# A Mamba layer's B rows broadcast by fp32 products of the uncut rows instead of bf16 parts

## The chip, the cores and the metric

The kernel runs on the 8 cores of one Trainium2 chip, one part of the batch per core (512 tokens), with the same program on each and no exchange between them. The metric is the device time of the slowest core, in microseconds (us). Each core has a matrix engine (TensorE, PE in the profile, with its weight loads as PEld), VectorE (DVE), ScalarE (ACT), GpSimd (POOL) and SyncE (SP), which here issues the transfers.

## The reference

Four layers run one after the other, each a sum of a sequence part and a feed-forward part. The change is in the last. Its sequence part is a Mamba block run in both directions, and its feed-forward part a mixture of 8 experts of which each token uses one:

```python
x_dbl = xc @ W_x.T
dt, Bm, Cm = jnp.split(x_dbl, [DT_RANK, DT_RANK + D_STATE], axis=-1)
dt = jax.nn.softplus(dt @ W_dt.T + b_dt)
A = -jnp.exp(A_log)
def step(h, inp):
    dt_t, u_t, B_t, C_t = inp
    h = h * jnp.exp(dt_t[:, :, None] * A) + (dt_t * u_t)[:, :, None] * B_t[:, None, :]
    y = jnp.einsum('bdn,bn->bd', h, C_t)
    return (h, y)
...
y = ys.transpose(1, 0, 2) + xc * Dp
y = y * jax.nn.silu(z)
return y @ W_out.T
```

D_STATE is 16, DT_RANK 8, the inner width 256, the model width 128. The whole is `x + 0.5 * (y_fwd + y_bwd)`, and the mixture is added to that.

## The kernel before

Channels lie on the 128 partitions and T = 512 time steps in the free dimension, so an inner tensor of 256 channels is 128 x 2 x 512. `layer3` writes one program per engine by hand. First comes a projection part: the norm, in and z products, the convolution, the 40 rows `rows[i]` (B in partitions 0 to 15, C in 16 to 31, dt in 32 to 39), the softplus input. Then comes the loop of `StateSpace`, NU = 32 units: for each direction i (forward, then backward) and each of the 16 states n, one unit u = 16 i + n:

- TensorE (`tensor_fold`) broadcasts row n of B over 128 partitions into PSUM bank u % 2. It waits until the dBu of unit u - 2 has been read from that bank (`dbu_out`).
- VectorE multiplies dt x by it (dBu, L2352, 128 x 1024) and runs two scans (L2359), one for each half of the channels.
- ScalarE makes exp(dt A) ahead of time, two activations for each unit (L2283), up to DEEP = 6 units ahead.
- GpSimd multiplies both halves by the broadcast row of C (L2429, L2434) and adds the first half into y (L2441). SyncE loads the row of C for each unit, 4 ahead. A scan may overwrite its buffer of three units before only when GpSimd is done with it (RING = 3).
- TensorE adds the second half into y in PSUM, three units later (SUM_LAG = 3), L2172.

The experts of `Top1Mixture` are interleaved by `take_turns`, one step after each unit. For each pair of experts 8 steps: two with the first products of one expert each (L2521, 4 products of 512 columns), four with half of the second products of one expert (L2529, 2 products each), two empty. The first pair begins after unit 2. ScalarE does the Gelu of a pair (L2554) in one piece after its unit 5, 13, 21, 29; VectorE evacuates an expert's output with the mask (L2589) after units 5, 7, 13, 15, 21, 23, 29, 31; GpSimd adds it to x after that (L2602). The second products of an expert wait until the output of the one before is evacuated (`y_out`).

How the broadcast is done: fp32 rows are cut into three bf16 parts that sum to them, laid on 96 partitions as `bc[i]`, and one bf16 product with `fold` (a 0/1 matrix with a one for row n of each part) sums and spreads them. Units 0 and 1 (WIDE = 2) don't use the parts: they multiply the uncut rows in fp32 by a column of the identity, over 32 partitions (L2121). The parts of the forward rows are made on GpSimd (`gpsimd_split`, 7 operations, L2409 to L2413) ahead of its other inputs. Those of the backward rows are made in the loop, with TensorE (`tensor_split`: an fp32 product and a bf16 one into one bank, L2111 and L2112, in units 8 and 9) and ScalarE (`scalar_part`: three copies with a cast, L2253, in units 8, 11 and 12). `tensor_split` uses bank 6, in which the experts' outputs also gather, and therefore waits at unit 8 until two of these are evacuated (`mix_read`).

After the last unit VectorE gates the backward y (L2339), TensorE multiplies it by W_out (L2177), and VectorE adds it to x (L2377), which is stored.

Of the kernel before, what the change touches and what calls it, by code (L numbers as in the profile page):

```python
# [1970 lines left out]
class StateSpace:  # L1971
# [10 lines left out]
    PARTS = 3  # L1982
# [6 lines left out]
    WIDE = 2  # L1989
    BACK_LINEAR, BACK_SPLIT, BACK_CURVED = 1, 9, 10  # L1990
    BACK_XW = 13

    def __init__(self, k, s, banks, pair, norm):
# [3 lines left out]
        self.bc = [sb(f"bc{d}", [self.PARTS * self.BC, T], BF16) for d in self.DIRS]  # L1997
# [28 lines left out]
        self.conv_bank, self.rest_bank = banks[1], banks[6]  # L2026
# [79 lines left out]
    def tensor_split(self, pe, parts):  # L2106

        pe.wait_ge(self.minus_out, 1)
        pe.wait_ge(self.parts[1], parts)
        rest, left = self.rest_bank[0:self.BC, :], parts * self.BC  # L2110
        pe.matmul(rest, self.k.w("ident")[0:self.BC, 0:self.BC], self.rows[1][0:self.BC, :], start=True, stop=False)  # L2111
        pe.matmul(rest, self.minus[0:left, :], self.bc[1][0:left, :], start=False, stop=True).then_inc(self.split_in, 1)  # L2112

    def tensor_fold(self, pe, u):

        i, n = divmod(u, N_STATE)
        bank = self.banks[u % 2]
        if u >= 2:
            pe.wait_ge(self.dbu_out, u - 1)
        if u < self.WIDE:  # L2120
            ins = pe.matmul(bank, self.k.w("ident")[0:self.BC, n:n + 1].broadcast_to([self.BC, P]), self.rows[0][0:self.BC, :],  # L2121
                            start=True, stop=True)
        else:
            pe.wait_ge(self.split_out, i + 1)
            ins = pe.matmul(bank, self.k.fold[:, n:n + 1].broadcast_to([self.PARTS * self.BC, P]), self.bc[i][:, :],  # L2125
                            start=True, stop=True)
        ins.then_inc(self.b_in, 1)

    def tensor(self, pe):
# [3 lines left out]
        for u in range(self.NU + self.SUM_LAG):  # L2133
# [122 lines left out]
    def scalar(self, act):  # L2256

        w = self.k.w
        for u in range(self.NU):
# [11 lines left out]
            if u == self.BACK_SPLIT - 1:  # L2271
                self.scalar_part(act, 0)
# [574 lines left out]
```

## Time and profile before

| | |
|---|---|
| Median of 3 runs | 676.68 us (675.53 to 678.66) |
| The profiled execution, own time | 674.67 us |
| Its span, slowest core (core 0) | 672.9 us; the cores 668.4 to 672.9 |
| Granted TensorE clock, mean of the span | 0.88 to 0.89 on all cores |
| Busy in the span: TensorE, VectorE | 554.2 us (82%), 490.8 us (73%) |
| Busy in the span: ScalarE, GpSimd | 339.6 us (50%), 286.6 us (43%) |
| Loop of layer 3 (first dBu to last sum) | 521.6 to 664.8 us |

Times in the trace count from the start of the span. "Busy" is the union of an engine's instructions. A timeline merges adjacent instructions of one kind: "x2" is two of them, its time runs from the start of the first to the end of the last; an fp32 product shows as two matmul records (two passes). A matmul's recorded duration is longer than the distance to the start of the next one, since they are pipelined; that distance is called its slot here. "[1.41 <-PE s_banks L2125]" is idle time of the engine ahead of the instruction and what ended it. The granted clock is 1.00 at 2.4 GHz and 0.50 at 1.2 GHz.

### The profile page before, as it was taken

The numbers are of one execution on the slowest core, as the hardware profiler recorded it, in microseconds if no ns is written. First come the engines' busy times: TensorE is split into PE (matmuls) and PEld (weight loads), VectorE is DVE, ScalarE is ACT, GpSimd is POOL, SyncE is SP. The second block draws the span as 40 slices with busy tenths as digits, with TensorE's granted clock in tenths as the row PEclk, the third lists the DMA queues.
The fourth block names the chain that finished last, engine by engine and source line by source line (L and its number), as shares of the span: only waits on it lengthen the run. The fifth ranks groups of instructions, "written<-read, shape, count | busy, mean of one in ns | idle before, by whom it ended". The sixth has DMA issues, their size and how long they took to land. (4 is left out here: it accounts for less than half of the span.)

```text
span 672.9 us, 6787 instructions; the slowest of 8 cores (668.4 to 672.9 us)
## 1 busy us (share of the span) xinstructions
PE 554.2 (82%) x1738; PEld 255.9 (38%) x1749; DVE 490.8 (73%) x967; ACT 339.6 (50%) x709; POOL 286.6 (43%) x280
## 2 busy tenths in 40 slices
PE   3878788797987886779999997996579788886966
PEld 2435343333543433254444444333353232332322
DVE  3898796657768976447777642886946788899995
ACT  0446688565567995132232221654216886736430
POOL 0462244324954544000000000330023979898995
PEclk9997697878987988968999996998679896989889
DMA  8950002221232123150212000000042223331110
GB/s 247 349 180 0 1 8 41 54 48 33 40 62 48 39 48 64 25 173 0 95 47 94 0 0 1 0 0 1 0 125 89 78 83 91 71 109 63 58 53 17
DMA packets 43430, 42.70 MB, mean 63 GB/s; under 512 B 35800, under 2 KB 36064, under 8 KB 42624
## 3 DMA queue, kind: packets, MB, share of 16 engines
q1 hardware_dynamic: 43392, 42.26, 23.1%
q8 instruction: 15, 0.25, 0.2%
q14 instruction: 23, 0.19, 0.1%
HBM read 33.53 MB, written 0.34 MB: 50 GB/s over the span
## 5 line engine op out<-in xcount | busy, mean ns | idle before, releaser
L2359 DVE TENSOR_TENSOR_SCAN s_ss_st<-s_ss_da,s_banks 128x512 f32<-128x512 f32 x64 | 74.6, 1207 | 1.1
L643 POOL TENSOR_SCALAR s_exps<-s_exps,s_inv 128x512 bf16<-128x512 bf16 x64 | 45.3, 715 | 62.2 <-DVE s_inv L713 62.2
L955 POOL TENSOR_TENSOR s_loc_work<-s_loc_work,s_loc_tot 128x384 f32<-128x384 f32 x32 | 28.0, 874 | 47.6 <-DVE s_loc_tot L1089 47.6
L696 DVE TENSOR_SCALAR_CACHE_REDUCE s_scores<-s_att_s 128x512 bf16<-128x512 f32 x64 | 43.5, 680 | 5.4 <-PE s_att_s L588 5.3
L2529 PE MATMUL s_banks<-s_hid,s_experts 128*128 128x512 f32 x64 | 34.6, 666 | 15.3 <-DVE s_norm_cen L2589 15.3
L2429 POOL TENSOR_TENSOR s_ss_hc<-s_ss_st,s_ss_cs 128x512 f32<-128x512 f32 x32 | 40.8, 1275 | 11.7 <-DVE s_ss_st L2359 11.6
L268 POOL TENSOR_TENSOR s_sc_n_rstd<-s_sc_n_var,held_pack 128x4 f32<-128x4 f32 x3 | 3.0, 1008 | 99.6 <-DVE s_sc_n_var L262 99.6
L619 ACT ACTIVATE s_exps<-s_scores 128x512 bf16<-128x512 bf16 x64 | 39.8, 622 | 6.7 <-DVE s_scores L699 6.6
L2434 POOL TENSOR_TENSOR s_ss_hc<-s_ss_st,s_ss_cs 128x512 f32<-128x512 f32 x31 | 40.6, 1308 | 0.0
L1489 DVE TENSOR_TENSOR s_hid<-s_gate,s_u_ps 128x512 f32<-128x512 f32 x32 | 22.0, 686 | 24.3 <-PE s_u_ps L1408 20.1
L629 ACT ACTIVATE s_junk_act<-s_exps 128x512 bf16<-128x512 bf16 x64 | 39.5, 618 | 0.1
L2172 PE MATMUL s_banks<-s_ss_hc,held_pack 128*128 128x512 f32 x64 | 36.1, 649 | 0.4 <-POOL s_ss_hc L2434 0.4
L1435 ACT ACTIVATE s_gate<-s_g_ps 128x512 f32<-128x512 f32 x32 | 18.4, 595 | 35.5 <-PE s_g_ps L1376 32.0
L2521 PE MATMUL s_banks<-xn,s_experts 128*128 128x512 f32 x64 | 32.9, 647 | 2.9 <-ACT s_hid L2554 2.0
L1376 PE MATMUL s_g_ps<-xn,s_experts 128*128 128x512 f32 x64 | 35.1, 635 | 0.0
L1408 PE MATMUL s_u_ps<-s_weighted_x,s_experts 128*128 128x512 f32 x64 | 33.6, 608 | 0.8 <-DVE s_weighted_x L1482 0.8
L588 PE MATMUL s_att_s<-s_att_k,s_att_q 64*128 64x512 bf16 x64 | 25.6, 424 | 10.0 <-DVE s_scores L696 6.2
L945 POOL TENSOR_TENSOR s_loc_rn<-s_loc_ss,held_pack 128x8 f32<-128x8 f32 x16 | 27.6, 1725 | 11.8 <-DVE s_loc_ss L1040 11.8
L611 ACT ACTIVATE s_rot<-s_att_s 128x512 bf16<-128x512 f32 x32 | 17.3, 595 | 28.6 <-PE s_att_s L549 21.4
L2554 ACT ACTIVATE s_hid<-s_banks,held_pack 128x512 f32<-128x512 f32 x32 | 21.9, 687 | 18.7 <-PE s_banks L2521 18.6
L999 ACT ACTIVATE s_loc_work<-s_loc_work,s_loc_nm 128x192 f32<-128x192 f32 x64 | 28.4, 448 | 2.4 <-DVE s_loc_nm L1085 2.3
L2352 DVE TENSOR_TENSOR s_banks<-s_ss_xcf,s_banks 128x1024 f32<-128x1024 f32 x16 | 19.6, 1227 | 13.3 <-PE s_banks L2125 12.4
(462 smaller groups left out, 1356.7 us busy)
## 6 DMA issues: line engine op xcount, KB each, us to landing
s_ss_cs<-held_c SPq DMA_DIRECT2D x32, 256.0 KB, 4.7
s_experts<-in_moe SPq DMA_DIRECT2D x8, 768.0 KB, 4.4
held_pack<-in_pack SPq DMA_DIRECT2D x1, 4947.5 KB, 40.6
s_experts<-in_moe SPq DMA_DIRECT2D x8, 512.0 KB, 6.4
held_pack_early<-in_pack_early SPq DMA_DIRECT2D x1, 3050.0 KB, 26.8
held_pack_early<-in_pack_early SPq DMA_DIRECT2D x1, 1357.0 KB, 9.1
held_packb<-in_packb SPq DMA_DIRECT2D x1, 1320.2 KB, 14.5
held_pack_early<-in_pack_early SPq DMA_DIRECT2D x1, 1024.0 KB, 17.1
```

Of the source, the lines that this page charges most:

```text
L619: act.activation(self.ex[:, u % self.EXPS, :], self.sc[:, u % self.SCORES, :], ACT.Exp).then_inc(self.e_ready, 1)
L629: act.activation(self.junk_act[:, :], self.ex[:, u % self.EXPS, :], ACT.Copy, accum_out=self.stat(self.tot, u)).then_inc(self.summed_act, 1)
L643: pool.tensor_scalar(row, row, self.stat(self.inv, u), 1.0, ALU.mult, ALU.mult).then_inc(self.scaled, 1)
L696: dve.tensor_scalar(row, self.s_ps[u % 2][:, :], 1.0, MASKED, ALU.mult, ALU.max, accum_out=top).then_inc(self.s_copied, 1)
L1376: pe.matmul(self.g_ps[m % 2][:, :], self.ring[:, e % self.SLOTS, n * P:(n + 1) * P], self.k.xn[:, :], start=True, stop=True).then_inc(self ...
L1408: pe.matmul(self.u_ps[m % 2][:, :], self.ring[:, e % S, DFF + n * P:DFF + (n + 1) * P], self.xs[:, e, :], start=True, stop=True).then_inc( ...
L2172: pe.matmul(y, w("ident"), self.hc[:, j % self.HCS, 1, :], start=False, stop=(n == N_STATE - 1)).then_inc(self.ysum, 1)
L2359: dve.tensor_tensor_scan(self.st[:, r, c, way], self.da[:, u % self.DEEP, c, way], self.dbu[:, c, way], 0.0, ALU.mult, ALU.add).then_inc(s ...
L2429: pool.tensor_tensor(self.hc[:, h, 0, :], self.st[:, r, 0, :], row, ALU.mult).then_inc(self.hc0_out, 1)
L2434: pool.tensor_tensor(self.hc[:, h, 1, :], self.st[:, r, 1, :], row, ALU.mult).then_inc(self.hc1_out, 1)
L2521: pe.matmul(self.h_ps[m % 2], self.ring[:, e % S, n * P:(n + 1) * P], k.xn[:, :], start=True, stop=True).then_inc(self.h_in, 1)
L2529: ins = pe.matmul(self.y_ps, self.ring[:, e % S, DFF + c * P:DFF + (c + 1) * P], self.hid[:, e % self.PAIR, c, :], start=(c == 0), stop=(c ...
```

## The change

All 32 folds are done as units 0 and 1 were: an fp32 product of `rows[i][0:32]` with a column of the identity, for which only `rows_out[i]` is awaited. The parts go, with all that makes them: `gpsimd_split`, `tensor_split`, `scalar_part`, the constant `minus`, the buffers `bc`, the wait `mix_read`, and the semaphores. Nothing is moved.

```diff
-    def tensor_split(self, pe, parts):
-        pe.wait_ge(self.minus_out, 1)
-        pe.wait_ge(self.parts[1], parts)
-        rest, left = self.rest_bank[0:self.BC, :], parts * self.BC
-        pe.matmul(rest, self.k.w("ident")[0:self.BC, 0:self.BC], self.rows[1][0:self.BC, :], start=True, stop=False)
-        pe.matmul(rest, self.minus[0:left, :], self.bc[1][0:left, :], start=False, stop=True).then_inc(self.split_in, 1)
-
     def tensor_fold(self, pe, u):
         i, n = divmod(u, N_STATE)
         bank = self.banks[u % 2]
         if u >= 2:
             pe.wait_ge(self.dbu_out, u - 1)
-        if u < self.WIDE:
-            ins = pe.matmul(bank, self.k.w("ident")[0:self.BC, n:n + 1].broadcast_to([self.BC, P]), self.rows[0][0:self.BC, :],
-                            start=True, stop=True)
-        else:
-            pe.wait_ge(self.split_out, i + 1)
-            ins = pe.matmul(bank, self.k.fold[:, n:n + 1].broadcast_to([self.PARTS * self.BC, P]), self.bc[i][:, :],
-                            start=True, stop=True)
+        pe.wait_ge(self.rows_out[i], 1)
+        ins = pe.matmul(bank, self.k.w("ident")[0:self.BC, n:n + 1].broadcast_to([self.BC, P]), self.rows[i][0:self.BC, :],
+                        start=True, stop=True)
         ins.then_inc(self.b_in, 1)
...
-            if u == self.BACK_SPLIT - 1:
-                pe.wait_ge(self.mix_read, 2)
-            if u in (self.BACK_SPLIT - 1, self.BACK_SPLIT):
-                self.tensor_split(pe, u - self.BACK_SPLIT + 2)
...
-    def scalar_part(self, act, part):
-        if part == 0:
-            act.wait_ge(self.rows_out[1], 1)
-            src = self.rows[1][0:self.BC, :]
-        else:
-            act.wait_ge(self.split_in, part)
-            src = self.rest_bank[0:self.BC, :]
-        ins = act.activation(self.bc[1][part * self.BC:(part + 1) * self.BC, :], src, ACT.Copy)
-        ins.then_inc(self.parts[1] if part < self.PARTS - 1 else self.split_out, 1)
...
-            if u == self.BACK_SPLIT - 1:
-                self.scalar_part(act, 0)
-            if u == self.BACK_CURVED + 1:
-                self.scalar_part(act, 1)
-            if u == self.BACK_CURVED + 2:
-                self.scalar_part(act, 2)
...
-        pool.tensor_scalar(self.minus[:, :], self.k.fold[0:2 * self.BC, :], -1.0, 1.0, ALU.mult, ALU.mult).then_inc(self.minus_out, 1)
...
-    def gpsimd_split(self, pool):
-        done = Chain(pool, self.pool_done)
-        bc, BC = self.bc[0], self.BC
-        pool.wait_ge(self.rows_out[0], 1)
-        left = self.rows[0][0:BC, :]
-        for j in range(self.PARTS - 1):
-            done(pool.tensor_copy(bc[j * BC:(j + 1) * BC, :], left))
-            done(pool.tensor_copy(self.part, bc[j * BC:(j + 1) * BC, :]))
-            done(pool.tensor_tensor(self.rest, left, self.part, ALU.subtract))
-            left = self.rest
-        pool.tensor_copy(bc[2 * BC:3 * BC, :], self.rest).then_inc(self.split_out, 1)
-        pool.wait_ge(self.split_out, 1)
...
                 ssm.gpsimd_inputs(pool, 0)
-                ssm.gpsimd_split(pool)
                 ssm.gpsimd_inputs(pool, 1)
```

## Rows read from the trace of the kernel before

**Rows 1.** Head of the page.

```profile
span 672.9 us, 6787 instructions; the slowest of 8 cores (668.4 to 672.9 us)
```

**Rows 2.** Timeline of GpSimd: start, us, line, out<-in, count, [idle before <-releaser].

```profile
653.29 1.29 POOL L2429 TENSOR_TENSOR s_ss_hc<-s_ss_st,s_ss_cs 128x512 f32<-128x512 f32 x1
...
656.96 1.29 POOL L2602 TENSOR_TENSOR x<-x,s_norm_cen 128x512 f32<-128x512 f32 x1
```

**Rows 3.** Timeline of VectorE, late in the loop, same columns.

```profile
646.41 1.23 DVE L2352 TENSOR_TENSOR s_banks<-s_ss_xcb,s_banks 128x1024 f32<-128x1024 f32 x1
...
650.14 1.23 DVE L2352 TENSOR_TENSOR s_banks<-s_ss_xcb,s_banks 128x1024 f32<-128x1024 f32 x1
...
654.29 1.22 DVE L2352 TENSOR_TENSOR s_banks<-s_ss_xcb,s_banks 128x1024 f32<-128x1024 f32 x1
```

**Rows 4.** Waits, 510 to 673 us: us in all, times, longest.

```profile
DVE s_banks L2352 <- PE s_banks L2125: 14.0, 8, 4.5
...
POOL s_ss_hc L2429 <- DVE s_ss_st L2359: 11.6, 6, 3.1
```

**Rows 5.** Timeline of TensorE at full clock, units 3 to 4.

```profile
539.41 3.78 PE L2521 MATMUL s_banks<-xn,s_experts 128*128 128x512 f32 x8
543.03 0.38 PE L2125 MATMUL s_banks<-s_ss_bcf,fold 96*128 96x512 bf16 x1
543.25 1.02 PE L2172 MATMUL s_banks<-s_ss_hc,held_pack 128*128 128x512 f32 x2
544.11 1.88 PE L2529 MATMUL s_banks<-s_hid,s_experts 128*128 128x512 f32 x4
```

**Rows 6.** Stretches: busy us (count) of PE, PEld, DVE, ACT, POOL; then granted clock, DMA.

```profile
556.00:569.00 13.00, 10.19 (x15) 2.47 (x14) 10.34 (x10) 7.47 (x11) 13.00 (x12) 0.62 0.39 99
640.00:650.00 10.00, 9.28 (x23) 3.46 (x21) 9.63 (x9) 6.21 (x9) 10.00 (x9) 1.00 0.21 62
```

**Rows 7.** Timeline of TensorE: products over few rows and their neighbours.

```profile
517.58 1.02 PE L2083 MATMUL s_banks<-s_ss_rowsf,s_ss_dt_wf 8*128 8x512 f32 x2
518.53 1.16 PE L349 MATMUL s_banks<-held_pack,s_pair_rstd_outer 128*128 128x128 f32 x8
519.62 1.91 PE L2075 MATMUL s_banks<-s_ss_xcb,s_ss_row_wb 128*40 128x512 f32 x4
521.46 1.12 PE L2121 MATMUL s_banks<-s_ss_rowsf,held_pack 32*128 32x512 f32 x2
```

**Rows 8.** Timeline of TensorE: the split of the backward rows, half clock.

```profile
559.40 1.91 PE L2111 MATMUL s_banks<-s_ss_rowsb,held_pack 32*32 32x512 f32 x2 [2.81 <-DVE s_norm_sq L2589]
561.11 0.63 PE L2112 MATMUL s_banks<-s_ss_bcb,s_ss_minus 32*32 32x512 bf16 x1
561.66 2.08 PE L2172 MATMUL s_banks<-s_ss_hc,held_pack 128*128 128x512 f32 x2
563.53 0.63 PE L2125 MATMUL s_banks<-s_ss_bcf,fold 96*128 96x512 bf16 x1
```

**Rows 9.** Timeline of VectorE: waits for the folds of units 3, 9, 12.

```profile
537.16 1.23 DVE L2352 TENSOR_TENSOR s_banks<-s_ss_xcf,s_banks 128x1024 f32<-128x1024 f32 x1 [4.53 <-PE s_banks L2125]
...
564.26 1.23 DVE L2352 TENSOR_TENSOR s_banks<-s_ss_xcf,s_banks 128x1024 f32<-128x1024 f32 x1 [1.41 <-PE s_banks L2125]
...
578.80 1.23 DVE L2352 TENSOR_TENSOR s_banks<-s_ss_xcf,s_banks 128x1024 f32<-128x1024 f32 x1 [1.10 <-PE s_banks L2125]
```

**Rows 10.** Timeline of TensorE: the fold of unit 3.

```profile
536.43 0.63 PE L2125 MATMUL s_banks<-s_ss_bcf,fold 96*128 96x512 bf16 x1
```

**Rows 11.** Timeline of VectorE: a gate, core 0, then core 3.

```profile
603.77 3.82 DVE L2339 TENSOR_TENSOR s_ss_ysf<-s_ss_ysf,s_ss_zf 128x512 f32<-128x512 f32 x1
...
603.53 1.06 DVE L2339 TENSOR_TENSOR s_ss_ysf<-s_ss_ysf,s_ss_zf 128x512 f32<-128x512 f32 x1
```

**Rows 12.** Timeline of TensorE: after the evacuation of expert 4.

```profile
623.08 3.75 PE L2529 MATMUL s_banks<-s_hid,s_experts 128*128 128x512 f32 x4 [5.52 <-DVE s_norm_cen L2589]
626.62 0.63 PE L2125 MATMUL s_banks<-s_ss_bcb,fold 96*128 96x512 bf16 x1
```

More of the change, by code:

```diff
@@ L1981 @@
     BC = 2 * N_STATE
-    PARTS = 3
     RING = 3
@@ L1988 @@
     BACK_ROWS = 8
-    WIDE = 2
-    BACK_LINEAR, BACK_SPLIT, BACK_CURVED = 1, 9, 10
+    BACK_LINEAR, BACK_CURVED = 1, 10
     BACK_XW = 13
@@ L1996, in __init__ @@
         self.z, self.xc, self.dt, self.ys = ([sb(f"{n}{d}", [P, CI, T]) for d in self.DIRS] for n in ("z", "xc", "dt", "ys"))
-        self.bc = [sb(f"bc{d}", [self.PARTS * self.BC, T], BF16) for d in self.DIRS]
         self.xp = [sb(f"xp{d}", [P, CI, self.PAD + T + self.PAD]) for d in self.DIRS]
@@ L2012, in __init__ @@
         self.c_rows = [s.sem(f"ss_c_rows{i}") for i in range(self.ROWS_C)]
-        (self.padded, self.turned_w, self.moved_w, self.taps_out, self.minus_out, self.in_in, self.in_out, self.z_in, self.z_out,
-         self.z_curved, self.conv_out, self.conv_pe, self.xc_out, self.rows_in, self.split_in, self.split_out, self.dt_in, self.b_in, self.da_out,
+        (self.padded, self.turned_w, self.moved_w, self.taps_out, self.in_in, self.in_out, self.z_in, self.z_out,
+         self.z_curved, self.conv_out, self.conv_pe, self.xc_out, self.rows_in, self.dt_in, self.b_in, self.da_out,
          self.dbu_out, self.st_out, self.hc0_out, self.hc1_out, self.hc_last, self.sum_out, self.ysum, self.gated, self.o_in,
          self.act_done, self.dve_done) = (s.sem(f"ss_{n}") for n in (
-             "padded", "turned_w", "moved_w", "taps_out", "minus_out", "in_in", "in_out", "z_in", "z_out", "z_curved", "conv_out",
-             "conv_pe", "xc_out", "rows_in", "split_in", "split_out", "dt_in", "b_in", "da_out", "dbu_out", "st_out", "hc0_out", "hc1_out", "hc_last",
+             "padded", "turned_w", "moved_w", "taps_out", "in_in", "in_out", "z_in", "z_out", "z_curved", "conv_out",
+             "conv_pe", "xc_out", "rows_in", "dt_in", "b_in", "da_out", "dbu_out", "st_out", "hc0_out", "hc1_out", "hc_last",
              "sum_out", "ysum", "gated", "o_in", "act_done", "dve_done"))
-        self.rows_out, self.dt_out, self.xw_out, self.parts = ([s.sem(f"ss_{n}{d}") for d in self.DIRS]
-                                                               for n in ("rows_out", "dt_out", "xw_out", "parts"))
-        self.dt_read, self.ys_out, self.pool_done, self.x_summed = (s.sem(f"ss_{n}") for n in ("dt_read", "ys_out", "pool_done", "x_summed"))
+        self.rows_out, self.dt_out, self.xw_out = ([s.sem(f"ss_{n}{d}") for d in self.DIRS]
+                                                               for n in ("rows_out", "dt_out", "xw_out"))
+        self.dt_read, self.ys_out, self.x_summed = (s.sem(f"ss_{n}") for n in ("dt_read", "ys_out", "x_summed"))
         self.x_banks = ((banks[0], banks[1]), (banks[4], banks[5]))
@@ L2025, in __init__ @@
         self.dt_banks = ((banks[2], banks[3]), (banks[5], banks[4]))
-        self.conv_bank, self.rest_bank = banks[1], banks[6]
+        self.conv_bank = banks[1]
     def sync_hold(self, sp, i):
@@ L2617, in layer3 @@
         mix = Top1Mixture(k, s, banks[4:6], banks[6], banks[5], banks[3], buffers, hidden)
-        ssm.mix_read = mix.y_out
         with nc.Block() as block:
```

2 lines of the change are left out of this document (removed).

## The prediction

> **What bounds the kernel now.** I began with the head of the page: the profiled execution spans 672.9 us on its slowest core, core 0 [rows 1]. Its own time is 674.67 us, so 1.77 us lie outside the span, and it stands 2.0 us under the median of 676.68. Only layer 3 changes, from about 495 us on, and in it the loop of 32 units that begins at 521.6.
>
> The timelines of the engines give the step of one unit. Late in the loop a unit takes GpSimd 3.67 us (653.29 to 656.96) [rows 2]: three operations of about 1.29, each overlapping the next by 0.07. An expert adds one more of them, 1.22. VectorE starts its dBu every 3.73 us (646.41 to 650.14), and 4.15 us where an evacuation of an expert lies between (650.14 to 654.29) [rows 3]. Over the 8 units of a pair of experts GpSimd therefore needs 8 x 3.67 + 2 x 1.22 = 31.8 us and VectorE 8 x 3.73 + 2 x 0.42 = 30.7. The end follows GpSimd, plus what it waited: 11.6 us in the loop, all for scans of VectorE, which in turn waited 14.0 us for the broadcast of B, the fold [rows 4].
>
> TensorE's price per step comes from its timeline at full clock [rows 5]: from one start to the next a fold takes 0.22 us, a C product summed into y 0.86, the four first products of an expert 3.62 (they alternate with ScalarE's Gelu), half of its second ones 1.72. Over 8 units that is 8 x 1.08 + 2 x 3.62 + 4 x 1.72 = 22.8 us of 31.8. TensorE is not the bound, but in a stretch of ten us it is already busy for 9.28, at the granted clock of 1.00 [rows 6].
>
> **What is added.** Thirty folds turn from one bf16 product over 96 rows into an fp32 one over 32 rows. It is recorded as two passes; at least it costs the 0.86 of every other fp32 product of 512 columns [rows 5], so 0.64 more (less is excluded: no fp32 product of this width has a shorter slot). The trace has two such folds (u = 0 and 1) and other products over few rows. Fold 1 takes 1.12 for its pair instead of 1.02, so 0.10 more on its first pass, and starts 0.10 after the last slot of L2075 ends (519.62 + 3 x 0.43 + 0.45 = 521.36) [rows 7]. Back to 128 rows: L349 starts 0.09 after the last slot of L2083 (517.58 + 2 x 0.43 = 518.44 to 518.53) [rows 7]. At the half clock, L2112 to L2172 takes 0.55 where a slot is 0.43, and the pair of L2172 after it 1.87 where L2111's is 1.71 [rows 8]: 0.28 for the way back. For full clock I take 0.20 in and 0.19 out, so a fold slot of 1.25 instead of 0.22: 1.03 more. I take the upper value, since the fold will always stand between products over 128 rows. Over 30 folds that is 19 to 31 us of TensorE.
>
> The Trainium skill says in "TensorEngine Tiling (Array Packing)", section "Tiling Modes", that a change of the tiling mode drains TensorE. The trace agrees with gaps of 0.09 to 0.28 us; without it the added sum would be the lower 19 us.
>
> With the longer slots the 8 units cost TensorE 8 x 2.11 + 7.24 + 6.88 = 31.0 us against GpSimd's 31.8. All of the room is used, so the question is what each fold meets. A fold may start when the dBu two units back is done, and VectorE can use it about 1.35 us after its start (0.20 + 0.86, the 0.16 by which a pass is recorded longer than its slot, and 0.1 to VectorE's start); now that is about 0.47.
>
> **What is removed.** The split of the backward rows: two pairs L2111 and L2112, at half clock 2.26 and about 2.3 us, and ahead of them 2.81 us in which TensorE stood on the y evacuation of expert 1 [rows 8]. Behind them stood folds 9 and 10, and VectorE waited 1.41 and 1.21 for them; folds 11 and 12 came 1.44 and 1.10 late, since expert 2's and 3's products stood behind the split too [rows 9] (of these four waits the first and the last have a row). This stretch had a granted clock of 0.62 [rows 6]. On ScalarE three copies of about 0.6 go, and its waits of 2.6 and 2.9 for the split, so Gelu of expert 2 is ready at about 564 instead of 571 and waits for TensorE. On GpSimd seven operations between 516.3 and 523.4 go; it starts unit 0 up to 1.9 us earlier, but waits for the scan of unit 3 anyway: nothing gained. The wait for the forward split goes, and the wait for the rows that replaces it is over before the first unit: nothing. The constant made in advance lies before all this: nothing.
>
> **The walk through the units** (VectorE's dBu; now -> then). Unit 3: the fold starts at 536.43 at half clock and takes 0.63 to its end [rows 10], and VectorE has waited 4.53 for it [rows 9]; two passes of 0.855 and 0.13 more let VectorE start at 538.7 instead of 537.16, +1.5. Before fold 4 lie the y products and expert 1's 3.62, each shifted: fold 4 goes out at 544.1 instead of 543.03 [rows 5], and VectorE starts at 545.4 instead of 543.5, +1.9. Units 5 to 8 keep 1.9: TensorE needs 1.25 + 0.86 + 1.72 = 3.83 in each and VectorE 3.73 to 4.15. Unit 8 is at 561.2. From there, without the split, fold 9 goes out at 561.5: VectorE runs on in steps of 3.73, unit 9 at 564.9 instead of 564.26 [rows 9], unit 10 at 568.7, unit 11 at 572.4. Expert 2 and 3 leave unit 12 about 0.3 late: 576.5 instead of 578.80 [rows 9], -2.3, and -2.2 from unit 13 on. GpSimd is not carried along fully: it ran without waits from unit 5, so it is 1.9 late at unit 8 less its old waits at units 10 to 12, three of the six of [rows 4] and 3.3 us in sum, thus -1.4 at unit 13.
>
> At unit 18 VectorE's gate of the forward direction takes 3.82 us on core 0 and ends only when GpSimd runs out of work [rows 11]; it hangs on GpSimd, so -1.4 for both. On core 3 the same line takes 1.06 [rows 11]. The Trainium skill, in "SBUF — State Buffer", section "SBUF: two separate sides", has the port pair that VectorE and GpSimd share held for one whole instruction; by that, the gate would wait for at most one GpSimd operation, 1.9 us in all, and the row of core 0 goes beyond it.
>
> Next point: in unit 22 TensorE waits for the evacuation of expert 4 (now 5.52 us), then runs the 1.72 of L2529 in 3.54, at half clock, and fold 23 starts at 626.62 [rows 12], so VectorE at 626.62 + 0.63 + 0.1 = 627.35, 0.9 late. Then: TensorE arrives at 617.9, the evacuation is done at 621.5, 3.54 more gives 625.2, and VectorE can start unit 23 at 626.5 to 627.3. Its wait grows from 0.9 to about 1.8 and takes up nearly all that was won. GpSimd -0.5. Units 24 to 31: the PE slots follow the dBu at 5.73 for units 26 and 27 and 3.83 for four more; I find folds 28 and 29 late by 0.2 and 0.0, others in time. GpSimd has 0.3 to 0.4 us in hand there and runs through: last unit at 661.5 instead of 656.96 + 1.22 + 3.69 = 661.9 [rows 2].
>
> **Forecast.** -0.4 us: span 672.5, own time 674.3, and as the median stands 2.0 above the profile, 676.3 us. In short: a split worth 2.2 to 3 us is paid back by late folds at units 3, 4 and 23.
>
> **Rivals.** (1) TensorE becomes the bound. In the walk folds 12, 23, 28, 29 have no reserve, and TensorE has 0.8 us in 8 units. Mechanism: one more half-clock stretch of about 4 us in units 19 to 31. It adds 3.54 - 1.72 = 1.8 to half an expert and 2.1 to one fold and y, 3.9 us in all; less GpSimd's 0.4 it gives +3.5 against the forecast, 679.8; two of them 683.7. For it: such stretches occur now after every wait for an evacuation [rows 8, 12], and of eight cores the slowest counts. Against it: TensorE waits less then (about 1 us instead of 3.2 at expert 3; 3.6 instead of 5.5 at expert 5; nothing for expert 7). It decides once VectorE's waits for folds 27 to 31 sum to over 0.4 us; I price it with one and a half stretches, 681.5. (2) Faster: the switches cost less than taken (slot 1.08), which gives back about 1 us at unit 23, and the 3.82 gate falls to 1.06 on the slow cores, 2.8 us: 672.5 with the forecast's gain. Against it: the rows of the switches agree with one another. (3) The change does not do what it says in time: the split's waits were only a place where VectorE and GpSimd lost time they lose elsewhere. Then the gain at 9 to 12 is zero and the +1.9 of units 3 to 8 stays at GpSimd: 678.6, still inside 0.5%.
>
> **How the numbers follow.** 0.5% is 3.4 us, about what a measurement of this kernel can tell from no change. Forecast 0.42 (674.5 to 678), rival 1 0.33, rival 2 0.15, rival 3 0.10. Rival 1 with one stretch lies on the border, so 0.30 of it and a little of rival 3 count as slower by over 0.5%: 0.32; faster by over 0.5%: 0.14, nearly all of rival 2; within: 0.54. The range takes in rival 2 and most of two half-clock stretches: 672.5 to 683.
>
> **What would show it.** Right: 64 fp32 passes of the fold over 32 rows and slots of 1.2 to 1.3; no wait of VectorE for folds 9 to 11; TensorE busy for over 9 of 10 us; VectorE's wait for folds about 10 us instead of 14, the largest at units 3, 4 and 23; GpSimd's wait near 11. Wrong: waits for folds 27 to 31 of a us or more (rival 1), a slot of 1.1 or less (rival 2), or folds 9 to 12 still late (rival 3). The forecast is wrong above all if the granted clock falls in other places than now.

## The result, and the profile after

| | before | after |
|---|---|---|
| Median (6 runs of each, alternating) | 676.8 us | 682.57 us |
| Ratio, with its 95% interval | | 1.0072 [1.0045, 1.01] |
| Profiled execution: own time, span | 674.67, 672.9 us | 681.77, 680.0 us |
| First dBu to the end of the span, median of 8 cores | 150.35 us | 155.25 us |
| First dBu to last dBu, core 3 | 136.3 us | 139.9 us |
| TensorE busy, slowest core | 554.2 us | 581.4 us |

The change costs 0.7%. In one of the six executions before and two of the six after, as in some of the experiments, some of the cores ran longer at a lower clock: the medians of the table hold these executions, while the ratio and the medians and lists of cores given below do not. The medians that belong to the ratio are 676.7 and 681.7 us, and of these 5.0 us 4.9 lie between the first dBu and the end. That stretch is therefore the measure used below. Its last piece is the store of the result, which lands after 2.0 us on most cores and after up to 4.4 on some, so the 32 units alone (first to last dBu) are given where that matters.

The head of the page and its row of TensorE, against [rows 1]:

```profile
span 680.0 us, 6820 instructions; the slowest of 8 cores (669.8 to 680.0 us)
PE 581.4 (85%) x1762; PEld 261.7 (38%) x1773; DVE 492.6 (72%) x967; ACT 337.8 (50%) x706; POOL 280.2 (41%) x272
```

From here on the rows of after are those of core 3: its first dBu starts at 521.58 us, like that of core 0 before (521.6), so their times can be laid side by side. The timeline of TensorE around units 3 to 5, against [rows 5, 10]:

```profile
536.45 2.07 PE L2108 MATMUL s_banks<-s_ss_rowsf,held_pack 32*128 32x512 f32 x2
538.45 2.08 PE L2141 MATMUL s_banks<-s_ss_ysf,held_pack 128*128 128x512 f32 x2
540.32 1.90 PE L2151 MATMUL s_banks<-s_ss_hc,held_pack 128*128 128x512 f32 x2
542.02 3.81 PE L2468 MATMUL s_banks<-xn,s_experts 128*128 128x512 f32 x8
545.76 1.12 PE L2108 MATMUL s_banks<-s_ss_rowsf,held_pack 32*128 32x512 f32 x2
546.81 1.13 PE L2151 MATMUL s_banks<-s_ss_hc,held_pack 128*128 128x512 f32 x2
547.78 1.88 PE L2476 MATMUL s_banks<-s_hid,s_experts 128*128 128x512 f32 x4
549.59 1.12 PE L2108 MATMUL s_banks<-s_ss_rowsf,held_pack 32*128 32x512 f32 x2
```

L2108 is the fold, L2151 the C product. A fold holds TensorE for 546.81 - 545.76 = 1.05 us, the product behind it for 0.97 where it was 0.86, and the step back after L2476 (547.78 to 549.59, 1.81) has 0.09 more than its 1.72. So 1.05 + 0.11 + 0.09 = 1.25 for a fold, where it was 0.22.

The granted clock of the stretches (PE, PEld, DVE, ACT, POOL busy with counts, then clock, DMA share and GB/s):

```profile
540.00:542.00 2.00, 2.00 (x3) 0.67 (x2) 2.00 (x2) 0.00 (x0) 0.76 (x1) 0.50 0.00 0
542.00:544.00 2.00, 2.00 (x6) 0.75 (x5) 0.21 (x1) 0.72 (x2) 2.00 (x3) 0.98 0.00 0
590.80:598.80 8.00, 7.85 (x9) 2.81 (x10) 5.44 (x6) 1.33 (x2) 4.97 (x4) 0.50 0.12 39
601.00:637.00 36.00, 36.00 (x75) 11.95 (x74) 34.45 (x31) 20.36 (x29) 34.00 (x28) 1.00 0.25 73
```

Half clock (0.50, 1.2 GHz) holds until 542, so the two products into y behind fold 3 took 3.57 us together (538.45 to 542.02). From 601 to 637 TensorE is busy all of the time, at full clock. VectorE's timeline, for units 3, 4 and 12, the product dt x x of the backward direction (L2291), an evacuation (L2536) and units 14, 15, against [rows 9]:

```profile
538.61 1.23 DVE L2314 TENSOR_TENSOR s_banks<-s_ss_xcf,s_banks 128x1024 f32<-128x1024 f32 x1 [5.98 <-PE s_banks L2108]
546.98 1.23 DVE L2314 TENSOR_TENSOR s_banks<-s_ss_xcf,s_banks 128x1024 f32<-128x1024 f32 x1 [4.77 <-PE s_banks L2108]
...
577.93 1.23 DVE L2314 TENSOR_TENSOR s_banks<-s_ss_xcf,s_banks 128x1024 f32<-128x1024 f32 x1 [0.34 <-PE s_banks L2108]
...
585.27 4.88 DVE L2291 TENSOR_TENSOR s_ss_xcb<-s_ss_dtb,s_ss_xcb 128x1024 f32<-128x1024 f32 x1
590.06 0.74 DVE L2536 SCALAR_TENSOR_TENSOR s_norm_cen<-s_banks,held_pack,s_mask 128x512 f32<-128x512 f32 x1
590.73 1.21 DVE L2314 TENSOR_TENSOR s_banks<-s_ss_xcf,s_banks 128x1024 f32<-128x1024 f32 x1
596.80 1.23 DVE L2314 TENSOR_TENSOR s_banks<-s_ss_xcf,s_banks 128x1024 f32<-128x1024 f32 x1 [2.49 <-PE s_banks L2108]
```

The row of L2291 is the one that nothing in the forecast answers to: 4.88 us. All eight cores show it at 4.85 to 4.88; before, all eight had 1.46 or 1.47. GpSimd's timeline of after at that place:

```profile
584.13 1.26 POOL L2388 TENSOR_TENSOR s_ss_ysf<-s_ss_ysf,s_ss_hc 128x512 f32<-128x512 f32 x1
585.36 1.26 POOL L2376 TENSOR_TENSOR s_ss_hc<-s_ss_st,s_ss_cs 128x512 f32<-128x512 f32 x1
586.59 1.25 POOL L2381 TENSOR_TENSOR s_ss_hc<-s_ss_st,s_ss_cs 128x512 f32<-128x512 f32 x1
587.80 1.25 POOL L2388 TENSOR_TENSOR s_ss_ysf<-s_ss_ysf,s_ss_hc 128x512 f32<-128x512 f32 x1
590.88 1.26 POOL L2549 TENSOR_TENSOR x<-x,s_norm_cen 128x512 f32<-128x512 f32 x1 [1.83 <-DVE s_norm_cen L2536]
```

VectorE asks at 585.27. GpSimd begins three more instructions after that and runs dry at 587.80 + 1.25 = 589.05; VectorE is done 1.1 later, at 590.15, and a product of this size takes 1.20 alone (below). The kernel before, core 0: VectorE's timeline at its L2329, the same product,

```profile
583.79 2.33 DVE L2359 TENSOR_TENSOR_SCAN s_ss_st<-s_ss_da,s_banks 128x512 f32<-128x512 f32 x2
586.04 1.47 DVE L2329 TENSOR_TENSOR s_ss_xcb<-s_ss_dtb,s_ss_xcb 128x1024 f32<-128x1024 f32 x1
```

and GpSimd's:

```profile
585.16 1.27 POOL L2429 TENSOR_TENSOR s_ss_hc<-s_ss_st,s_ss_cs 128x512 f32<-128x512 f32 x1
586.38 2.25 POOL L2434 TENSOR_TENSOR s_ss_hc<-s_ss_st,s_ss_cs 128x512 f32<-128x512 f32 x1
```

There VectorE got its turn inside 1.47 us, and GpSimd's L2434 is the one that was held (2.25 instead of 1.26). L2434 needs the second scan, which ended at 586.12 (583.79 + 2.33), just when VectorE asked; in the changed kernel the next instruction's input, the first scan of unit 13, had been there for about 1.1 us (an estimate: half of the 2.33 us of the two scans). TensorE after the late evacuation at 590.06, against [rows 12]:

```profile
590.95 3.75 PE L2476 MATMUL s_banks<-s_hid,s_experts 128*128 128x512 f32 x4 [4.41 <-DVE s_norm_cen L2536]
594.63 2.07 PE L2108 MATMUL s_banks<-s_ss_rowsf,held_pack 32*128 32x512 f32 x2
596.63 2.08 PE L2151 MATMUL s_banks<-s_ss_hc,held_pack 128*128 128x512 f32 x2
```

It stood for 4.41 us and came back at half clock, so fold 15 was 2.49 late. The waits of core 3 from 510 us on (us in all, times, longest), against [rows 4]:

```profile
POOL s_ss_hc L2376 <- DVE s_ss_st L2321: 17.6, 7, 5.9
DVE s_banks L2314 <- PE s_banks L2108: 14.7, 9, 6.0
PE s_banks L2476 <- DVE s_norm_cen L2536: 4.4, 1, 4.4
```

VectorE's stops between the first and the last dBu, core 3 of both kernels (its 150.4 and 155.2 us are the medians of the cores):

| place | before | after | |
|---|---|---|---|
| folds 3 to 5 late | 7.27 | 10.98 | +3.7 |
| folds 9 to 13 late | 6.65 | 0.57 | -6.1 |
| the product dt x x, unit 13 | 1.46 | 4.88 | +3.4 |
| fold 15 late | 0.49 | 2.49 | +2.0 |
| units 16 to 18: an evacuation 0.88, fold 16 0.30, gate | 1.06 | 2.75 | +1.7 |
| folds 23 to 31 late | 1.83 | 0.42 | -1.4 |

They sum to +3.3 of the +3.6 measured. The tail behind the last dBu adds 1.2 (14.1 to 15.3): in it VectorE's last C product, which like dt x x reads two tensors in SBUF, takes 2.11 instead of 0.74.

Core 3 stands for most of the cores, but not for all. The same program on core 6 is back at full clock 16.0 us behind its first dBu (519.32), in time for the products into y. A stretch of core 6, and its units 3 and 4 on VectorE:

```profile
535.40:542.00 6.60, 6.60 (x15) 2.34 (x16) 3.56 (x3) 2.74 (x5) 2.90 (x3) 1.00 0.00 0
536.47 1.23 DVE L2314 TENSOR_TENSOR s_banks<-s_ss_xcf,s_banks 128x1024 f32<-128x1024 f32 x1 [6.10 <-PE s_banks L2108]
543.06 1.23 DVE L2314 TENSOR_TENSOR s_banks<-s_ss_xcf,s_banks 128x1024 f32<-128x1024 f32 x1 [2.99 <-PE s_banks L2108]
```

Its dt x x takes 4.88 too, and TensorE stands for 4.42 us behind it. But half clock then ends at 590.0, 3.4 us after it began (on core 3 at 600, after 10.2), fold 15 is late by 1.18 and the gate takes 1.07. Its 32 units take 135.25 us, where core 3 takes 139.9 and the cores of the kernel before 132.5 to 137.1, median 136.3. Six of the eight cores have the late return, 20.2 to 21.0 us behind the first dBu; cores 4 and 6 have an early one (10.6 and 16.0), and core 4 takes 136.7 us. So the loss of the 32 units hangs on when the clock comes back: the long dt x x is on every core, and where the clock is back early in units 3 and 4 little or nothing is lost. The metric is the slowest core's time, and most cores have the late return.

### The profile page after: what moved, and what is told of

It is laid out like the page before. It is cut to its first block and busy times, and to the rows that moved or that the text cites. A ratio compares the mean times of both kernels' runs of the same rounds, so it can differ in the third digit from the quotient of the medians.

```text
span 680.0 us, 6820 instructions; the slowest of 8 cores (669.8 to 680.0 us)
## 1 busy us (share of the span) xinstructions
PE 581.4 (85%) x1762; PEld 261.7 (38%) x1773; DVE 492.6 (72%) x967; ACT 337.8 (50%) x706; POOL 280.2 (41%) x272
## 5 line engine op out<-in xcount | busy, mean ns | idle before, releaser
L2151 PE MATMUL s_banks<-s_ss_hc,held_pack 128*128 128x512 f32 x64 | 37.5, 670 | 0.2 <-DVE s_ss_hc L2333 0.2
L2476 PE MATMUL s_banks<-s_hid,s_experts 128*128 128x512 f32 x64 | 32.8, 638 | 4.4 <-DVE s_norm_cen L2536 4.4
L875 PE MATMUL s_loc_bank<-s_loc_k,s_loc_q 64*128 64x192 f32 x128 | 25.0, 435 | 6.6 <-DVE s_loc_work L1081 5.9
## 6 DMA issues: line engine op xcount, KB each, us to landing
held_packb<-in_packb SPq DMA_DIRECT2D x1, 1320.2 KB, 14.1
held_pack_early<-in_pack_early SPq DMA_DIRECT2D x1, 1024.0 KB, 16.8
```

The costliest lines, as they stand in the source:

```text
L2151: pe.matmul(y, w("ident"), self.hc[:, j % self.HCS, 1, :], start=False, stop=(n == N_STATE - 1)).then_inc(self.ysum, 1)
L2476: ins = pe.matmul(self.y_ps, self.ring[:, e % S, DFF + c * P:DFF + (c + 1) * P], self.hid[:, e % self.PAIR, c, :], start=(c == 0), stop=(c ...
```

## The experiments

The expectations weigh two causes. One is in TensorE: a fold over 32 rows stands between products over 128, and each switch costs. The other is between VectorE and GpSimd: without the stops at units 9 to 12 GpSimd has work in hand when VectorE asks for dt x x, and VectorE is made to wait for all of it. Times are those of the first dBu to the end; the changed kernel has 155.25.

### Forward parts restored

Edit to the changed kernel: `gpsimd_split` again, and the folds of units 2 to 15 in bf16 over 96 rows; the backward direction stays fp32 over 32 rows, and nothing of `tensor_split` returns.

```diff
+        if i == 0 and u >= 2:
+            pe.wait_ge(self.split_out, 1)
+            pe.matmul(bank, self.k.fold[:, n:n + 1].broadcast_to([3 * self.BC, P]), self.bc[:, :], ...)
+            return
```

> Undoes the forward half alone: units 2 to 15 fold the bf16 parts again, made on GpSimd as before; the backward half stays fp32 and without its split. Theory A (the fp32 folds' TensorE time in the first, half-clock units is the loss): the waits for folds 3 and 4, 10.7 us on core 2 of the changed kernel, go back to about 7.3, so some 3.5 us less than the changed kernel, near 678 to 679. Theory B (VectorE's product dt x for the backward direction, 4.86 us instead of 1.46, starved by GpSimd's queue, and what follows from it, is the loss): that product still takes 4.8 us, since VectorE now runs even freer, and the time stays near 682. Both in part: 3.5 us off with the 4.8 still there.

Measured: 150.3 to 152.4 on cores 0, 1, 4 and 5, so about 3.5 less, with the long dt x x still there. That is the expectation's third case, both in part. First to last dBu 133.6 instead of 139.9; folds 3 and 4 late by 4.63 and 2.63 instead of 5.98 and 4.77; dt x x 5.16. Within the 32 units the folds' cost lies in the forward half: with the 16 backward ones unchanged they are 6.3 us shorter. Of this 1.4 to 3.4 is given back in a longer tail (16.7 to 18.7 instead of 15.3), in which the product with W_out meets half clock (3.44 instead of 1.98) and on three of the four cores the store lands late. Half clock behind fold 3 ended by 16.8 us behind the first dBu on these cores. The long dt x x stays with no fp32 fold ahead of it but those of units 0 and 1, so it doesn't come from the new folds.

### fp32 folds over 128 rows

Edit: `rows` has 128 partitions, cleared by GpSimd at the start, and a fold multiplies all of them, 88 of zeros. It gives the same sum, and TensorE no longer changes the number of rows from one product to the next.

```diff
-        ins = pe.matmul(bank, self.k.w("ident")[0:self.BC, n:n + 1].broadcast_to([self.BC, P]), self.rows[i][0:self.BC, :],
+        ins = pe.matmul(bank, self.k.w("ident")[:, n:n + 1].broadcast_to([P, P]), self.rows[i][:, :],
```

> The fold's product is taken over 128 rows, of which 88 are zero, so that TensorE never changes between 32 and 128 rows; the two memsets lie in GpSimd's idle time at the start of the stage. Theory A: the slot of fold plus y falls from 2.11 to 1.72 us (0.38 less for each of 32 units, half of it hidden), the waits of 0.2 to 0.3 at folds 11, 12, 28 and 29 go, those of folds 3 and 4 shrink by about 0.8 us in sum: 1 to 2 us less than the changed kernel. Theory B: nothing at the dt x product, so at most that 1 to 2 us, 680 to 682. If the page's drain is not what costs here, slots stay at 1.24.

Measured: 149.4 to 150.9 on cores 2 to 7, median 149.5, 5.8 less than the changed kernel, where 1 to 2 were expected. TensorE's timeline of core 2 at units 4 and 5 has slots of 0.86 (545.47 - 544.61, 546.33 - 545.47) and no gap behind L2478 (1.71):

```profile
537.58 1.86 PE L2109 MATMUL s_banks<-s_ss_rowsf,held_pack 128*128 128x512 f32 x2
539.27 1.02 PE L2142 MATMUL s_banks<-s_ss_ysf,held_pack 128*128 128x512 f32 x2
...
544.61 1.02 PE L2109 MATMUL s_banks<-s_ss_rowsf,held_pack 128*128 128x512 f32 x2
545.47 1.02 PE L2152 MATMUL s_banks<-s_ss_hc,held_pack 128*128 128x512 f32 x2
546.33 1.88 PE L2478 MATMUL s_banks<-s_hid,s_experts 128*128 128x512 f32 x4
548.04 1.02 PE L2109 MATMUL s_banks<-s_ss_rowsf,held_pack 128*128 128x512 f32 x2
```

The y products behind fold 3 are at full clock here, 0.86 each, where the changed kernel had them at half. That is most of the gain: the 32 units take 134.0 us here, against 139.9 on a core of the changed kernel with the late return and 135.25 on core 6 with the early one (135.2 on two cores when the same kernel ran again). So the longer slots by themselves are worth about 1.3 us, and the clock's return 4.65. The return goes with the number of rows, though not without exception. Of the 40 cores profiled with all folds in fp32 over 32 or 64 rows, 31 were back at full clock only 19.3 to 21.1 us behind the first dBu; of the 24 with folds over 128 rows none later than 16.3. What decides it on a core isn't shown.

### The product dt x x left out

Edit: at unit 13 VectorE clears one column instead. The backward direction then runs on without dt in its input, so this kernel leaves out that product.

```diff
+        if i:
+            dve.memset(self.mark[:, :], 0.0).then_inc(self.xw_out[i], 1)
+            return
```

> The changed kernel without VectorE's product dt x of the backward direction (its place is kept by a memset of one column; backward y is then computed from x alone). Theory B: 4.86 us of VectorE go, and with them most of TensorE's wait of 4.39 for the evacuation of expert 2, the half clock after it and the 2.49 us wait for fold 15: 6 to 8 us less than the changed kernel, 674 to 676. Theory A: only the 1.46 us that the product takes when it is not starved, 680 to 681.

Measured: 153.3 to 153.4 on cores 0 to 3, only 1.9 less, which neither theory had. The gate at unit 18 (L2305 here), 1.58 in the changed kernel, takes 5.13 to 5.19 in its place; core 0:

```profile
597.45 0.66 DVE L2305 TENSOR_TENSOR s_ss_ysf<-s_banks,s_ss_zf 128x512 f32<-128x512 f32 x1
598.03 5.14 DVE L2305 TENSOR_TENSOR s_ss_ysf<-s_ss_ysf,s_ss_zf 128x512 f32<-128x512 f32 x1
```

The half whose input is in PSUM takes 0.66, the half with two inputs in SBUF 5.14. The wait belongs to the first such instruction that meets GpSimd with work in hand, and moves on when that one goes.

### bf16 folds without any split

Edit: folds of units 2 to 31 in bf16 over 96 rows, but only the first part is made (one copy for each direction), the others are zero. This rounds B to bf16 and so leaves out its lower bits. It is the removal alone.

```diff
+            if u == 8:
+                ...
+                act.activation(self.bc[1][0:self.BC, :], self.rows[1][0:self.BC, :], ACT.Copy).then_inc(self.split_out, 1)
```

> The removal alone: all folds from unit 2 on are bf16 products over 96 rows as before, but only the first of the three parts is made (the other two are zero, so B is rounded to bf16): no split on TensorE, no waits for it. Theory A: the removal is worth the 2 to 3 us of the prediction and the fp32 folds are what costs: 673 to 675, and the dt x product takes 1.5 as before. Theory B: without the split VectorE runs ahead of GpSimd's queue and the product takes over 4 us here too: 676 to 679, no better than before.

Measured: 148.2, 150.5, 146.7 and 148.3 on cores 2, 3, 6 and 7, middle 148.25; dt x x 5.15 to 5.2. So the removal gives 150.35 - 148.25 = 2.1 us, the second pass and fp32 take 149.5 - 148.25 = 1.25, and folds over 32 rows instead of 128, with the late return of the clock, 155.25 - 149.5 = 5.75. These sum to the loss of 4.9 by construction. The first two stand on four cores that differ by 3.8 us among themselves; by the 32 units they are 136.3 - 133.5 = 2.8 and 134.0 - 133.5 = 0.5. The long dt x x comes with the removal alone; what the removal would give without it was not run.

### GpSimd yields at unit 13

Edit to the changed kernel: one wait of GpSimd for dt x x.

```diff
+            if u == self.BACK_XW:
+                pool.wait_ge(self.xw_out[1], 1)
```

> The changed kernel, but GpSimd waits ahead of unit 13's first product until VectorE's product dt x of the backward direction is done. Only the order on the shared path is changed; GpSimd gets a wait of about 1.2 us. Theory B1 (GpSimd's queue of ready operations holds VectorE off): the product takes 1.2 to 1.5 instead of 4.86, the evacuation of expert 2 comes 3.4 earlier, TensorE's wait falls from 4.39 to about 1, and fold 15 is no longer 2.49 late. Loop and end, 155.3 us on the undisturbed cores, fall by 3 to 6. Rival B2 (the product is slow by itself behind the split's removal, or another port user holds it): it stays near 4.9. Rival B3 (moved only): the forward gate at unit 17 takes the wait instead, 5.1 as in the kernel without the product, and the total falls by under 2.

Measured: 150.9 to 153.0, median 152.3, so 3.0 less; own times 676.79 and 680.02. VectorE's timeline, core 4, dt x x and the gate:

```profile
582.76 1.20 DVE L2291 TENSOR_TENSOR s_ss_xcb<-s_ss_dtb,s_ss_xcb 128x1024 f32<-128x1024 f32 x1
...
600.23 5.26 DVE L2301 TENSOR_TENSOR s_ss_ysf<-s_ss_ysf,s_ss_zf 128x512 f32<-128x512 f32 x1
```

dt x x falls from 4.88 to 1.20 and fold 15 is in time, but the gate rises from 1.58 to 5.26 and fold 23 is now late by 1.4 to 1.9. On the five cores with the late return of the clock the 32 units take 138.0 or 138.7, against 139.9 or 140.6, and the tail is 1.0 shorter; on the three with the early one (16.0) they take 136.7, 1.5 more than core 6 of the changed kernel. By itself this wait moves the cost and gains only where the clock is late.

### 128 rows and the yield together

> The same wait in the kernel whose folds go over 128 rows, in which the product took 5.17 and the loop to the end 149.5 us. Here GpSimd sets the end, and stood idle 1.82 + 1.19 + 1.54 us after the product; with the wait it stands about 1.2. B1: 2 to 3 us less, 147. B3: the gate at unit 17 takes 3.8 to 5 instead of 1.08, the loop stays at 149 to 150.

Measured: 147.9 to 152.2, middle 149.9, and own times of 677.7 to 678.8. dt x x 1.5, gate 4.15 to 5.27. Against 128 rows alone (149.5) nothing is won: here the cost moved in full, to the gate and to fold 23, which is late by up to 2.2.

### The changed kernel again

> The changed kernel itself, as the control on this chip: by what its trace showed, the loop to the end 155.3 us, the product dt x 4.87, folds 3 and 4 waited for 10.7 us in sum, 0.5 to 1.0% over the kernel before.

Measured: 152.4 to 157.5, median 155.3 of eight cores, dt x x 4.85 to 4.9, own times 680.58, 680.83 and 682.63. The median repeats. So does the split of the cores: six have the late return of the clock and 139.9 to 140.6 us for the 32 units, cores 2 and 3 the early one and 135.2. The cores over 157 are two on which the store lands after 4.3 and 4.4 us.

### Forward parts, 128 rows backward, and the yield

> Forward units on the bf16 parts made by GpSimd (folds 3 and 4 waited for 7.3 us in sum instead of 7.75), backward units in fp32 over 128 rows, with GpSimd's wait at unit 13: the cheapest choice for each half. Theory A and B1 together: 0.5 to 1 us less than the kernel with all folds over 128 rows and the wait, about 146.5 for the loop to the end, and 3 to 4 us less than the kernel before (150.3). If the half clock at the experts sets the rest, the gain stays under 2.

Measured: first to last dBu 132.4; 147.4 to 149.3 on cores 2 to 5; own times 676.37 and 676.61; gate 4.2 to 4.5. The 146.5 of the expectation isn't reached. The gate is the largest stop left behind unit 4.

### A second yield, at the gate

Edit: that of the previous experiment, and a wait of GpSimd for the forward gates ahead of unit 17.

```diff
+            if u == N_STATE + 1:
+                pool.wait_ge(self.gated, CI)
```

> Forward units on the bf16 parts, backward units in fp32 over 128 rows, and GpSimd waits for VectorE twice: ahead of unit 13 for the product dt x, and ahead of unit 17 for the two gates of the forward direction. With the first wait alone the gate took 4.2 to 4.5 us on every core and GpSimd then stood idle 3.1 us ahead of unit 18. If GpSimd's ready queue is what holds VectorE off, the gate falls to 1.1 to 1.4, GpSimd's wait moves to unit 17 (about 1.2) and unit 18 starts 2 us earlier: loop to the end 145.5 to 147, 1.5 to 2 less than with one wait, 0.4 to 0.8% under the kernel before. If the place only moves again (to the last product st x C of VectorE, or to the half clock after an evacuation), the gain is under 1.

Measured: 673.9 us median of 10 runs; ratio to the kernel before 0.996 [0.9936, 0.9983]. First to last dBu 127.8 on most cores, 4.6 us less than in the previous experiment, the gate 0.68 to 1.42. But part of the wait does move on to a third place: VectorE's last C product, again with two inputs in SBUF, takes 3.3 us on seven cores instead of 1.5, and the tail is 16.6 to 18.9. From the first dBu to the end the median is 145.9, where the four cores of the previous experiment had 147.4 to 149.3.

### Folds over 64 rows

> The changed kernel with its folds over 64 rows, of which 24 are zero. One look at the slots: 0.86 for fold and for y, as over 128 rows, if only the use of 32 rows costs a drain; 1.05, 0.96 and a gap of 0.09, as over 32 rows, if every size under the full array does (the 96-row bf16 folds of the kernel before had none). Then folds 3 and 4 are waited for 10.7 us in sum again and the loop to the end is 155; otherwise 7.75 and 149.5.

Measured: slots as over 32 rows (543.35, 544.40, 545.36 on core 3: 1.05 and 0.96), 154.6 or 154.7 on seven of eight cores, own time 679.42. Seven cores have the late return of the clock too. The rows are cleared here as in the kernel with 128 rows, so it isn't the clearing that made that one faster. A fold over 64 rows pays for the switch as one over 32 does; the 96 rows of [rows 5] don't.

### Switches without fp32

Edit to the kernel before: its bf16 folds read only the first part, over 32 rows; the split is still made. This too rounds B to bf16 in the folds.

```diff
-            ins = pe.matmul(bank, self.k.fold[:, n:n + 1].broadcast_to([self.PARTS * self.BC, P]), self.bc[i][:, :],
+            ins = pe.matmul(bank, self.k.fold[0:self.BC, n:n + 1].broadcast_to([self.BC, P]), self.bc[i][0:self.BC, :],
```

> The kernel before, with its 30 bf16 folds taken over the first 32 of the 96 rows, so over the first of the three parts (B rounded to bf16); the split and its waits are all still there. It isolates the change of row count at an unchanged number of passes. Theory A (the drain at each switch is the larger part of the loss): a fold slot of about 0.4 to 0.5 and a y slot of 0.96 instead of 0.22 and 0.86, some 0.3 to 0.4 per unit, and a loop to the end 2 to 5 us over the 150.3 of the kernel before. Rival (the second pass in fp32 is what costs): slots unchanged within 0.1 and 150 to 151.

Measured: 676.65 us median of 6 runs, ratio to before 0.9997 [0.9964, 1.003]; 150.8 from the first dBu to the end, where it was 150.35. The switches are there, on core 0 as follows (fold 0.31 instead of 0.22, the product behind it 0.97, L2529 1.82 with its gap):

```profile
544.82 0.39 PE L2125 MATMUL s_banks<-s_ss_bcf,fold 32*128 32x512 bf16 x1
545.13 1.13 PE L2172 MATMUL s_banks<-s_ss_hc,held_pack 128*128 128x512 f32 x2
546.10 1.88 PE L2529 MATMUL s_banks<-s_hid,s_experts 128*128 128x512 f32 x4
547.91 0.38 PE L2125 MATMUL s_banks<-s_ss_bcf,fold 32*128 32x512 bf16 x1
```

About 0.3 us for each unit, and the 0.5 us between the two medians is within the interval of the ratio: an expectation that gave the switches a price of their own in the end misses. Half clock behind fold 3 ended by 17 us behind the first dBu on all eight cores, on this one by 537.15, in time for the second product into y. The 5.75 us is what the switches cost together with fp32 passes on a full TensorE and the clock's late return, not what they cost anywhere.

### 128 rows and both yields

Edit: all 30 folds fp32 over 128 rows, GpSimd waiting at unit 13 and at the gate.

> All folds in fp32 over 128 rows (the change's own simplification kept) with both waits of GpSimd. As in the kernel with the parts forward: the gate 1.1 to 1.4 instead of 4.2 to 5.3, loop to the end 147 to 148 instead of 149.9, 0.3 to 0.6% under the kernel before. If the place only moves, it stays at 149 to 150.

Measured: 674.16 us median of 10 runs, ratio to before 0.9952 [0.9934, 0.997]; 145.9 to 146.2 on all eight cores, less than the 147 to 148 expected. The waits of core 0, and VectorE's last C product there, against core 3 of the changed kernel (the last row):

```profile
POOL s_ss_hc L2382 <- DVE s_ss_st L2323: 9.1, 3, 4.9
DVE s_banks L2316 <- PE s_banks L2109: 8.7, 3, 5.0
...
POOL s_ss_hc L2382 <- DVE s_ss_xcb L2293: 1.2, 1, 1.2
...
POOL s_ss_hc L2382 <- DVE s_ss_ysf L2303: 0.6, 1, 0.6
...
654.58 3.34 DVE L2335 TENSOR_TENSOR s_ss_hc<-s_ss_st,s_ss_cs 128x512 f32<-128x512 f32 x1
...
665.65 2.11 DVE L2333 TENSOR_TENSOR s_ss_hc<-s_ss_st,s_ss_cs 128x512 f32<-128x512 f32 x1
```

GpSimd gives 1.2 and 0.6 us at its two new waits, and its waits for scans fall from 17.6 to 9.1. The 32 units take 129.4 us, 5.6 less than with one wait, and the longer last C product (3.3 instead of 1.5 on six cores) gives 1.8 of that back. All that the change takes out stays out, the three parts and their split, and the kernel is 0.5% faster than the one before.

## Why the prediction was wrong

- The slot of a fold, 0.22 to 1.25, and TensorE busy for all of ten us: as measured (1.25; 36.00 of 36 us).
- Unit 3, VectorE at 538.7: measured 538.61.
- Unit 4, "fold 4 goes out at 544.1": it went at 545.76, and VectorE started at 546.98 instead of 545.4. This is the first step that failed. The working took over the y products at full clock from the kernel before, where half clock ended about 538.5. It lasted until 542, 20.4 us behind the first dBu. With fp32 folds over 128 rows it ended 16.0 us behind (539.27 - 523.3, core 2), before the change by 17.0 (538.55 - 521.6). Core 6 of the changed kernel, with full clock from 16.0 on, has 23.7 us from the first dBu to that of unit 4 (543.06 - 519.32), which is the forecast's 545.4 - 521.6 = 23.8; core 3 has 25.4. So the walk was right up to here for the clock that it assumed, and most cores, the slowest among them, had the other. The prediction named this weakness ("The forecast is wrong above all if the granted clock falls in other places than now.") and gave it no price here.
- Units 5 to 12: the 1.6 us were carried on unchanged (unit 8 at 562.83 for 561.2, unit 11 at 574.00 for 572.4). No waits for folds 9 to 11, as forecast; rival 3 is out. Only the gain at unit 12 was 0.9 and not 2.3 for that reason (577.93 after 578.80).
- Unit 13, the product dt x x, was left in the walk at its old duration without a word. This is the second step that failed: +3.4, and behind it 4.41 us of TensorE, half clock and +2.0 at fold 15. Together these are the larger entry of the table, but dt x x doesn't make the loss by itself: core 6 has it too, with +0.7 at fold 15, and its 32 units are 1.0 shorter than those of core 3 before. Removing VectorE's stops at units 9 to 12 gave GpSimd work in hand, three instructions of it. The row that warned of it was on the table: the gate's 3.82 at unit 18 [rows 11], read as hanging on GpSimd there, and not applied to the other instruction of the same kind five units earlier. The Trainium skill, "SBUF — State Buffer", section "SBUF: two separate sides", says that a VectorE instruction with two inputs in SBUF and a GpSimd one exclude each other for the whole of the one that started first. The trace agrees on which instructions are hit (two inputs in SBUF 4.88, one of them in PSUM 1.23) and goes beyond this in how long: three GpSimd instructions that began after VectorE had asked.
- Unit 18: the forecast let the gate hang on GpSimd with 1.4 us less; it took 1.58 in all. With dt x x left out or brought forward it took 5.13 to 5.26: the two places trade one wait.
- Units 22 and 23: a wait for the evacuation of expert 4 and half clock, fold 23 late by 1.8. Neither came. TensorE ran through from 601 to 637 at 1.00 and waited for no evacuation, so the 1.8 us charged there weren't paid.
- Folds 28 and 29 late by 0.2 and 0.0: 0.19 and 0.23.
- Rival 1 has nearly the time that came (681.5 for 682.57), by luck, since the mechanism is another: no half-clock stretch came in units 19 to 31, the one added was in units 14 to 16, after a wait for VectorE. The tail, not costed at all, adds 1.2.
- So VectorE's waits for folds are 14.7 us, not 10, and GpSimd's 17.6, not 11.

In short: the costs of the fold were right (1.25), and what failed is the clock taken for the products behind fold 3 and a term put at nothing without a reason, the wait of dt x x for GpSimd. Left open: what sets the clock's return on a core; the tail's 2.11 and 3.3, which were not tried apart; that VectorE got in at 586.04 before the change because GpSimd's next instruction was not yet released is argued from the two timelines (the yields show only that a waiting GpSimd lets it in).

## What to carry to other kernels

When a stop of VectorE is removed, look downstream for its instructions with two inputs in SBUF, and cost each at all the work that GpSimd may have released by then, not at its duration in the old trace. A wait of GpSimd for that instruction costs GpSimd 0.6 to 1.2 us; one alone moved the cost to the next such place (3.0 us won, or nothing), and the second won 4 us more with 128 rows, with a third place still open. Before trading operand parts for fp32 over few rows, pad the operand with zeros to the neighbours' 128 rows: here that was worth 5.75 of the 7.0 us that the new folds cost, about 1.3 by shorter slots and the rest by the clock. Price a product on TensorE at both clocks where the stretch lies near a change, and look at every core: two cores of one program differed by 4.65 us with it.

## What the runs showed of the hardware

- GpSimd kept its turn over VectorE's instruction with two inputs in SBUF for up to three instructions that it began after VectorE had asked: 4.83 to 5.2 us for a product of 1.20, on all eight cores of every kernel that had GpSimd with work in hand. Where GpSimd waited on a semaphore it took 1.20 to 1.55.
- A product between products over 128 rows costs at full clock 0.29 us more as one bf16 pass over 32 rows and 0.39 as two fp32 passes over 32 or 64 (1.05 for 0.86, 0.97 for 0.86 behind it, 0.09 ahead of it); 96 rows in bf16 cost nothing that shows [rows 5]. The Trainium skill's "TensorEngine Tiling (Array Packing)", section "Tiling Modes", has a drain at each change of mode; the trace agrees with these gaps.
- The switches cost 5.75 us with fp32 passes on a full TensorE (1.3 where the clock was back early) and nothing clear of noise (0.9997) with bf16 ones, where it had room.
- At half clock a fold over 32 rows takes 2.00 (538.45 - 536.45), one over 128 rows 1.69 (539.27 - 537.58). The clock came back 19.3 to 21.1 us behind the first dBu on 31 of 40 cores with fp32 folds over 32 or 64 rows, and by 16.3 on all 24 with 128 rows. The same program did both (16.0 and 20.4).
